# One gathered tile in each of 13 chunks moved to SyncE's DMA queue, one more far tile in each chunk, and node work spread over two turns

### Which function is being tuned?

```python
msg = relu(x[src] + edge_attr @ We + be)              # 412500 x 64
aggr = segment_sum(msg, dst, num_segments=12500)
h = (1.0 + eps_gin) * x + aggr
h = relu(h @ W1 + b1) @ W2 + b2
h = where(h >= 0, h, 0.2 * h)
h = (h - mean(h)) / sqrt(var(h) + 1e-5) * gamma + beta
out = layernorm(x + h)
```

### What does the change do?

1. From the second chunk on, group 1 of a chunk's second turn has one near tile fewer (13 tiles in all). The addresses of its 128 rows are loaded from DRAM into SyncE's registers, and SyncE issues one DMA of 256 bytes for each row into a buffer of its own; the issues are spread over 19 groups before (18 for the first tile), some 7 in a group, after the key of the next far tile. ScalarE copies the buffer to its place in the slot.
2. In the fourth turn of every chunk group 3 has a second far tile too, so a chunk has 36 far tiles and not 35 (13 more in all). There is a sixth key table for it.
3. For this the loops of TensorE, VectorE, GpSimd and SyncE run over chunks, with five turns written out in the body.
4. VectorE's and ScalarE's node work is spread over two turns of the chunk, and the two steps of a normalisation after the square lie in two groups.

```diff
+EARLY, LATE = 3, 5
+EARLY_AT = 3
+HOT_BUFFER = {7: [0, 1, 0, 1, 0, 1, 2], 8: [0, 1, 0, 1, 0, 1, 0, 1]}
+DIRECT_AT, DIRECT, DIRECT_TILE = 1, 1, TG - 2
+DIRECT_FIRST = (TURNS_PER_CHUNK + DIRECT_AT) * TURN + DIRECT
+NDIRECT = len(range(DIRECT_FIRST, NG - 1, TURNS_PER_CHUNK * TURN))
+DIRECT_GROUPS = (TURNS_PER_CHUNK - DIRECT_AT) * TURN - (DIRECT + SLOTS + 1)
...
+        def near_tiles(turn, q):
+            return TG - sum(of == q for of, _ in far_tiles(turn)) - has_direct(turn, q)
...
+        def sp_load_rows(sp, i, first, end):
+
+            _, nodes = nc.values_load_multi_w_load_instructions(
+                direct_src[bass.ds(i, 1), first:end], engines=(mybir.EngineType.SP,),
+                min_val=0, max_val=N - 1)
+            if first == 0 and not isinstance(i, int):
+                sp.wait_ge(direct_placed, i)
+            for k, node in enumerate(nodes):
+                sp.dma_start(direct_rows[first + k:first + k + 1, :], x_be[bass.ds(node, 1), :]).then_inc(direct_loaded, 16)
+
+        def act_place(act, turn):
+
+            i, g, s = direct_index(turn), TURN * turn.n + DIRECT, DIRECT % SLOTS
+            act.wait_ge(direct_loaded, 16 * P * (i + 1))
+            act.wait_ge(rows_added, g + 1)
+            nc.scalar.activation(rows[:, s, DIRECT_TILE * D:(DIRECT_TILE + 1) * D], direct_rows[:],
+                                 ACT.Copy).then_inc(direct_placed, 1)
...
                         for q in range(TURN):
-                            sp_index(sp, turn, q, far=True)
+                            sp_index(sp, turn, q)
                             sp_edge(sp, *at(turn, q, 1))
-                            if q == DOUBLE:
+                            if is_double(turn, q):
                                 sp_far(sp, turn, q, TG - 1)
-                            if q + 1 == DOUBLE:
-                                sp_far(sp, turn, q + 1, TG - 2)
-                            elif not (last and q == TURN - 1):
-                                sp_far(sp, *at(turn, q, 1), TG - 1)
+                            after = at(turn, q, 1)
+                            if has_far(*after):
+                                sp_far(sp, *after, first_tile(*after))
+                            if i is not None:
+                                load_rows(i, groups, nth + q)
...
-                    with pool.Fori(FAR_TURN, TURNS) as turn:
-                        for q in range(TURN):
-                            pool_group(pool, turn, q, far=True)
+                    with pool.Fori(0, NCHUNKS - 2) as c:
+                        for turn in whole_chunk(c):
+                            for q in range(TURN):
+                                pool_group(pool, turn, q)
...
-                def finishing_turn(c, turn):
-                    group(turn, 0)
-                    group(turn, 1)
-                    group(turn, 2)
+                def finishing_turns(c, first, second):
+                    for q in range(3):
+                        group(first, q)
                     dve_leaky(dve, c)
+                    group(first, 3)
                     dve_centre(dve, c, 0)
-                    group(turn, 3)
+                    group(first, 4)
+                    dve_spread(dve, c, 0)
+                    group(first, 5)
                     dve_scaled(dve, c)
-                    group(turn, 4)
+                    group(second, 0)
                     dve_affine(dve, c)
+                    group(second, 1)
                     dve_join(dve, c)
+                    group(second, 2)
                     dve_centre(dve, c, 1)
-                    group(turn, 5)
+                    group(second, 3)
+                    dve_spread(dve, c, 1)
+                    group(second, 4)
                     dve_finish(dve, c)
+                    group(second, 5)
```

More of the change, by code:

```diff
@@ L23 @@
 from contextlib import ExitStack
+from dataclasses import dataclass, replace
 import numpy as np
@@ L70 @@
 PIECE = CX
[L71 to L74, removed]
+EARLY, LATE = 3, 5
+EARLY_AT = 3
+TURNS_PER_CHUNK = 5
+HOT_BUFFER = {7: [0, 1, 0, 1, 0, 1, 2], 8: [0, 1, 0, 1, 0, 1, 0, 1]}
 HOT_BUFFERS = 3
-NEAR_TILES = [TG - sum(of == q for of, _ in FAR_ITEMS) for q in range(TURN)]
-NDOUBLE = TURNS - FAR_TURN
+NLATE = TURNS - FAR_TURN
+EARLY_FIRST = EARLY_AT * TURN + EARLY
+EARLY_STEP = TURNS_PER_CHUNK * TURN
+NEARLY = len(range(EARLY_FIRST, NG - 1, EARLY_STEP))
 FULL = NCLASSES - 1
@@ L110 @@
     (SUMMED, SUMMED2), (CENTRED, CENTRED2), (SQUARED, SQUARED2), (INVERTED, INVERTED2))
+@dataclass(frozen=True)
+class Turn:
+    n: object
+    near: tuple
+    first_far: object = None
+    doubles: tuple = ()
+    early_row: object = None
+    direct: bool = False
+    chunk: object = None
 def build(nc, x, xT, x_chunks, x_classes, src, dst, far_rows, far_cols, edges, consts, We, be, W1, b1, W2, b2,
@@ L258, in filled, with plain @@
         def filled(turn, q):
[L260 to L268, removed]
+            return 2 * turn.n + q // SLOTS + 1
+        def plain(n):
+            return Turn(n, (2 * TG * n,) * SLOTS)
@@ new lines, in far_tiles, with has_direct, next_turn @@
+        def far_tiles(turn):
+            if turn.first_far is None:
+                return []
+            return [(q, t) for q in range(TURN) for t in range(TG - 1 - (q in turn.doubles), TG)]
+        def has_direct(turn, q):
+            return turn.direct and q == DIRECT
+        def near_tiles(turn, q):
+            return TG - sum(of == q for of, _ in far_tiles(turn)) - has_direct(turn, q)
+        def next_turn(turn):
+            near = tuple(turn.near[s] + near_tiles(turn, s) + near_tiles(turn, s + SLOTS) for s in range(SLOTS))
+            n, first_far = turn.n + 1, turn.first_far
+            if first_far is not None:
+                first_far = first_far + len(far_tiles(turn))
+            elif isinstance(n, int) and n == FAR_TURN and turn.doubles is not None:
+                first_far = 0
+            if isinstance(n, int) and n == TURNS:
+                first_far = None
+            return Turn(n, near, first_far, (LATE,))
@@ new lines, in chunk_turns @@
+        def chunk_turns(first, chunk, turns):
+            got = []
+            for i in range(turns):
+                turn = next_turn(got[-1]) if got else first
+                turn = replace(turn, chunk=chunk)
+                if i == EARLY_AT:
+                    turn = replace(turn, doubles=(EARLY, LATE), early_row=NFAR + NLATE + chunk)
+                if i == DIRECT_AT and not (isinstance(chunk, int) and chunk == 0):
+                    turn = replace(turn, direct=True)
+                got.append(turn)
+            return got
@@ new lines, in build, with whole_chunk @@
+        first_chunk = chunk_turns(plain(0), 0, TURNS_PER_CHUNK)
+        second_at = next_turn(first_chunk[-1])
+        second_chunk = chunk_turns(second_at, 1, TURNS_PER_CHUNK)
+        third_at = next_turn(second_chunk[-1])
+        def whole_chunk(c):
+            near = tuple(a + (b - a) * c for a, b in zip(second_at.near, third_at.near))
+            first_far = second_at.first_far + (third_at.first_far - second_at.first_far) * c
+            first = Turn(TURNS_PER_CHUNK * (c + 1), near, first_far, (LATE,))
+            return chunk_turns(first, c + 1, TURNS_PER_CHUNK)
@@ L270, in at, with left_turns, tail_turn, gathers @@
+        def left_turns():
+            first = next_turn(whole_chunk(NCHUNKS - 3)[-1])
+            return chunk_turns(first, NCHUNKS - 1, LEFT_TURNS)
+        def tail_turn():
+            return next_turn(left_turns()[-1])
+        def gathers(turn, q):
+            return 16 * (turn.near[q % SLOTS] + sum(near_tiles(turn, p) for p in range(q % SLOTS, q + 1, SLOTS)))
         def at(turn, q, ahead):
             q += ahead
-            return turn + q // TURN, q % TURN
+            return (turn, q) if q < TURN else (next_turn(turn), q - TURN)
@@ L275, in has_far, with first_tile @@
         def has_far(turn, q):
-            if not isinstance(turn, int):
-                return True
-            return FAR_TURN <= turn < TURNS
+            return turn.first_far is not None
         def is_double(turn, q):
-            return q == DOUBLE and has_far(turn, q)
+            return has_far(turn, q) and q in turn.doubles
+        def first_tile(turn, q):
+            return TG - 2 if is_double(turn, q) else TG - 1
         def pe_sums(pe, turn, q, be_in_rows):
             s, u = q % SLOTS, q % PRES
-            pe.wait_ge(rows_added, TURN * turn + q + SLOTS + 1 - PRES)
+            pe.wait_ge(rows_added, TURN * turn.n + q + SLOTS + 1 - PRES)
@@ L301, in by_row_tile, with dve_rows @@
             return ap.rearrange("p (h r x) -> p h r x", h=HALVES, r=ROW_TILES)
-        def dve_rows(dve, turn, q, far, last=False):
-            g, s = TURN * turn + q, q % SLOTS
+        def dve_rows(dve, turn, q, last=False):
+            g, s = TURN * turn.n + q, q % SLOTS
             dve.wait_ge(win_ready, g + 1)
```

(155 more changed lines are left out.)

124 lines of the change are left out of this document (76 added, 48 removed).

### Where does the old version spend its time?

One profiled execution on the slowest core, in us unless ns is written; L12 is line 12 of the kernel. 1 busy time (PEld: TensorE's weight loads), 2 busy tenths in 40 slices (PEclk: granted clock), 3 DMA queues, 4 the chain that ended last, 5 costly groups with the idle time before them and its releaser, 6 DMA issues.

```text
span 3501.5 us, 65232 instructions
## 1 busy us (share of the span) xinstructions
PE 3237.4 (92%) x21337; PEld 2585.3 (74%) x21337; DVE 2178.0 (62%) x2864; ACT 346.6 (10%) x526; POOL 2626.3 (75%) x2772
## 2 busy tenths in 40 slices
PE   2699999999999999999999999999999999999996
PEld 1477777777777777777777777777777777777775
DVE  6566666656656656656656656556557566566565
ACT  2001001001001001001001011011011011010001
POOL 7777777777777777777777777777777777777775
PEclk9999999999999999999999999999999999999998
DMA  7322222222222222222222222222222222222221
GB/s 184 65 53 50 54 52 56 51 51 57 51 51 56 52 51 56 51 54 52 53 53 53 52 53 53 51 55 53 51 55 54 49 55 53 52 51 55 51 53 41
DMA packets 291752, 196.28 MB, mean 56 GB/s; under 512 B 131066, under 2 KB 244929, under 8 KB 291464
## 3 DMA queue, kind: packets, MB, share of 16 engines
q0 software_dynamic: 88576, 90.88, 14.0%
q1 hardware_dynamic: 196406, 91.83, 10.4%
q10 hardware_dynamic: 6738, 13.16, 1.3%
HBM read 188.96 MB, written 6.64 MB: 56 GB/s over the span
## 4 chain that ended last, share of the span: by engine, by line
PE 26%; DMA 25%; POOL 24%; issue 13%; DVE 9%; SPq 1%; DVEq 1%; POOLq 0%; ACT 0%; ACTq 0%
POOL rows L249 24%; PE far_x L601 22%; DMA rows<-x_be,index 15%; DMA index<-src_groups 9%; DVE far_hot L588 3%; PE pre L294 2%; DVE msg L311 2%; PE win L323 2%; DVE wide_hot L612 1%; DVEq L344 1%; SPq L641 1%; DMA hT<-x_T 1%; PE far_x L603 0%; SPq L635 0%; DVE wide_hot L516 0%
## 5 line engine op out<-in xcount | busy, mean ns | idle before, releaser
L249 POOL DMA_INDIRECT rows<-x_be,index x2672 | 2529.5, 947 | 814.2 <-issue 748.7
L601 PE MATMUL far_x<-x_parts,far_hot 128*128 128x512 f32 x10920 | 2628.1, 397 | 0.0
L601 PEld LDWEIGHTS far_x<-x_parts,far_hot 128*128 128x128 f32 x10920 | 2020.7, 188 | 450.6 <-issue 4.8
L588 DVE TENSOR_TENSOR far_hot<-far_key,dve_const 128x1664 fp32r<-128x1664 int32 x455 | 855.0, 1879 | 0.0
L612 DVE TENSOR_TENSOR wide_hot<-far_x,far_mask 128x512 f32<-128x512 f32 x455 | 312.9, 688 | 641.4 <-PE far_x L603 635.1
L311 DVE TENSOR_TENSOR msg<-pre,rows 128x512 f32<-128x512 f32 x403 | 277.0, 687 | 562.8 <-DMA rows<-x_be,index 525.8
L330 ACT ACTIVATE msg<-msg 128x512 f32<-128x512 f32 x403 | 254.3, 631 | 2694.2 <-DVE msg L311 2694.2
L294 PE MATMUL pre<-We_diag,edge 64*128 64x128 f32 x3224 | 295.0, 303 | 154.6 <-DVE msg L311 154.5
L294 PEld LDWEIGHTS pre<-We_diag,edge 64*128 64x128 f32 x3224 | 216.8, 191 | 265.7 <-DVE msg L311 157.5
L618 DVE TENSOR_REDUCE rows<-wide_hot 128x64 f32<-128x512 f32 x455 | 312.3, 686 | 27.9
L323 PE MATMUL win<-onehot,msg 128*64 128x64 f32 x6448 | 281.9, 231 | 17.1 <-ACT msg L330 10.6
(11 more groups left out here) (74 smaller groups left out, 305.0 us busy)
## 6 DMA issues: line engine op xcount, KB each, us to landing
edge<-edge_groups SPq DMA_DIRECT2D x403, 128.0 KB
rows<-x_be,index POOLq DMA_INDIRECT x2672
far_key<-far_keys SPq DMA_DIRECT2D x455, 64.0 KB
index<-src_groups SPq DMA_DIRECT2D x403, 4.0 KB
x_class<-x_classes ACTq DMA_DIRECT2D x13, 256.0 KB
hT<-x_T ACTq DMA_DIRECT2D x2, 1568.0 KB, 15.0
xc<-x_chunks ACTq DMA_DIRECT2D x14, 224.0 KB
out<-y ACTq DMA_DIRECT2D x14, 224.0 KB, 2.4
```

What stands on the lines that cost most here:

```text
L249: pool.indirect_dma_start(out=rows[:, s, t * D:(t + 1) * D], out_offset=None, in_=of, in_offset=bass.IndirectOffsetOnAxis(ap=index[:, s, t ...
L588: nc.vector.tensor_tensor(far_hot[:, buffer, :, :], far_key[:].unsqueeze(1).to_broadcast((P, NCLASSES, P)), class_nodes.unsqueeze(2).to_br ...
L601: nc.tensor.matmul(far_x[:, bank, :], far_hot[:, buffer, k, :], x_parts[:, part, k * CX:(k + 1) * CX], start=(k == 0 and part == 0), stop= ...
```

### How fast was the old version?

| what | before |
|---|---|
| median of 3 runs | 3506.03 us |
| the profiled execution | 3503.32 us |
| its span | 3501.5 us |
| GpSimd (POOL) busy | 2626.3 us, 75% |
| TensorE (PE) busy | 3237.4 us, 92% |
| VectorE (DVE) busy | 2178.0 us, 62% |
| ScalarE (ACT) busy | 346.6 us, 10% |
| mean granted TensorE clock | 0.995 |
| DMA | 196.28 MB in 291,752 packets, 56 GB/s |

### What happened to the run time?

The kernel now needs 20.2% more time.

| what | before | after |
|---|---|---|
| median | 3505.86 us (4 runs) | 4214.13 us (4 runs) |
| ratio of the times | | 1.202, 95% interval 1.200 to 1.204 |
| span of the profiled execution | 3501.5 us | 4213.1 us |
| TensorE busy | 3237.4 us, 92% | 3539.9 us, 84% |
| GpSimd busy | 2626.3 us, 75% | 2600.4 us, 62% |

The account below looks back on a forecast made before the run. The prediction took GpSimd to bound the kernel, with TensorE just beside it: 3506 us, less 32 for the gathers removed, plus 8 for imperfect fit, gave 3482 us, range 3467 to 3540.

Parts of the forecast that it names:

- GpSimd bounds, and 26 gathers fewer give 32.4 us: GpSimd's gathers set the kernel's time; taking 26 away at 1.248 us each saves 32.4 us, all on the path.
- TensorE nearly becomes a second bound, 8 us off the gain: TensorE, busy 250.3 to 250.6 us of a 253 us chunk, fits imperfectly beside GpSimd; a quarter of the gain, 8 us, lost.
- The turn with two double groups: Fourth turn of a chunk, where TensorE gets two double groups: three slots should absorb it.
- Moved node work and ScalarE's copy are free: The moved node work and ScalarE's copy lie on idle engines; no time was added for them.
- SyncE's sum: SyncE's row fetches 4.1 us, some more for loading registers, old issues 1.8 us: 6 to 8 of a group's 8.5 us.
- The way to the other side: A row costs SyncE over 1 us, keys come late, 0.3 us a group: about 3545 us; slower had chance 0.24.

### Why was the prediction wrong?

The main cause of the measured 4214 us: SyncE, which issues the transfers in order, became the engine that sets the time in 19 of a chunk's 30 groups. Loading and checking the addresses of seven rows from DRAM into its registers took 6.0 us a group and issuing the fetches 2.8 us; with its old issues that is 10.7 us between two far-tile keys (the table rows from which VectorE builds the one-hot of a far tile) where the kernel without the load needs 161.8 / 19 = 8.5 us a group. The keys came late, and VectorE waited 1401 us for them. With as many fetches at addresses computed from the loop's register the kernel took 3473.4 us.

- **GpSimd bounds, and 26 gathers fewer give 32.4 us: right.** With fetches and without the load the time was 3473.4 us, against 3505.7 - 32.4 = 3473.3 us (the interval of the gain is 26 to 39 us).
- **TensorE nearly becomes a second bound, 8 us off the gain: the busy time right, the 8 us too careful.** In the kernel with fetches and without the load TensorE was busy for 250.1 us of a chunk of 253.7 us, and it has 71% of the last chain, but no loss shows: the whole 32 us came. The turn with two double groups costs nothing that shows either.
- **Moved node work and ScalarE's copy are free: consistent, not isolated.** With the direct tile back at GpSimd, and so without the copy, the kernel took 3487.8 us; with the copy and no address load it came out at the full gain.
- **SyncE's sum, 4.1 us of fetches, "some more" for loading registers and 1.8 us of old issues, "it just fits": the step that failed.** The fetches were taken too dear: 0.41 us each, 2.8 us for seven. The load was given next to nothing: "some more" left it about 0 to 2 us of the 6 to 8, and it took 6.0. Of these, 1.04 us are a pointer, 2.9 the values, and the rest register operations and checks, about 0.25 us a value. The trace before had no load from DRAM on SyncE, but it had loads of single values from SBUF, 305 ns on VectorE (median of 403) and 483 ns on SyncE. At these prices 6.7 values are 2.0 to 3.2 us, an estimate, and the sum becomes 7.9 to 9.1 us against 8.5: the load was no small term even by the trace at hand.

```profile
L344 DVEq TENSOR_LOAD <-first_int x403: 299/305/459, 40.3 to 3478.9; - x135
...
L654 SPq TENSOR_LOAD <-flag x1: 483/483/483, 47.7 to 47.7; - x1
```

- **Groups with two keys, and the loop's jump, were left out.** SyncE waits between two keys for the first one's one-hot; in the changed kernel the second key comes 5.0 us after the first (mean of 48), so such a group takes 15.5 us, and there are four of them in the 19. The trace before showed such a pair too:

```profile
1704.44 8.95 SPq L641 DMA_DIRECT2D far_key<-far_keys  x2
```

  With the addresses loaded from SBUF in place of DRAM 14 of the 19 turns took 8.1 us as the mean, inside the 8.5 us, and the kernel still took 3683 us. Its four turns with two keys took 13.6 us each, 20 us over together; the turn with the jump back of the chunk-long loop took 10.9 us, 2 us over; the other 14 were 6 us under; and the 19 groups were 16.65 us over.
- **The way to the other side was the right one, at a tenth of its size.** It named SyncE passing its time per group and the key coming late, and put it at 0.3 us a group, 74 us less 32. The excess was 59.80 / 19 = 3.1 us a group, 743 us in all. Its condition, over 1 us a row with load and check, came true: 8.9 us for seven rows are 1.27 us each. Its sum is 3506 + 74 - 32 = 3548 us and not 3545, and either lies above the range that ended at 3540. A queue that "just fits" by an unmeasured term deserved a wide range and no 0.66 for faster.

The Trainium skill, page "Runtime: NRT & Kernel Launch", section "Instruction fetch mechanics", gives about 200 ns for each register loaded, from HBM, even in bulk. Seven loads would be 1.4 us by it, an estimate from that page. The trace differs, both ways: seven values from DRAM took 2.9 us, 0.42 us each, where they did not begin at a multiple of four, and eight that did took 1.09 us, 0.14 us each. The loads from SBUF, 1.63 us as the median for six or seven values, come near its figure. The measurement decides.

What was not run: the keys on a queue of their own beside the full load, and addresses loaded in parts that begin at multiples of four. That the late key is the link by which SyncE holds the others, and not the late indices (GpSimd waited 382 us for them), rests on the waits and the chain; both come from the same full SyncE.

### What carries over to other kernels?

An engine that only issues transfers has a budget as well: add up everything it does between two transfers that someone waits for, register loads, checks and its own waits in order, and compare it with the time of a group and not with its idle share. Addresses in registers are cheap when they are computed (128 row fetches a chunk cost nothing that shows here) and dear when they are loaded and checked (6.0 us for seven from DRAM, 3.5 us from SBUF). Look at where each load begins before the count is fixed: eight values in one aligned load took less time than six here. Look at the groups with two dependent issues first: an average turn that fits hides them.

### What did the runs show of the hardware that was not expected?

- A load of 6 or 7 values into SyncE's registers took 2892 ns from DRAM (median) and 1632 ns from SBUF; the DRAM form, when its row is chosen by a register, also loads a pointer, 1038 ns.
- Where the values began at a multiple of four, the load was shorter: for seven 1836 ns against 2929 ns from DRAM and 1116 ns against 1642 ns from SBUF (medians), and eight took 1091 ns from DRAM and 731 ns from SBUF. No run changed the beginning alone; the cuts of the list made the cases.
- Row fetches of 256 bytes with the address in a register were issued every 0.41 us, closer together than the index and edge fetches in the trace before (0.61 us), and 1,664 of them cost nothing that shows.
- The granted clock fell from 0.995 to 0.927 where TensorE stood still part of the time, and was back at 0.995 with the direct tile at GpSimd. In the 19 slow groups it was 0.90, in the 11 others 0.96 (window, length, busy us by engine, clock after the fifth engine, of the changed kernel):

```profile
1665.00:1876.00 211.00, 175.43 (x1032) 139.37 (x1031) 97.51 (x126) 11.97 (x19) 116.33 (x124) 0.90 0.18 40
1876.00:1968.00 92.00, 83.47 (x548) 66.68 (x546) 59.65 (x81) 12.37 (x19) 67.27 (x71) 0.96 0.24 56
```

- The jump back of SyncE's chunk-long loop took 2.40 to 2.56 us, once in each of 11 chunks, with some 1,100 instructions in the body; the loop of the kernel before, with 76 in the body, took 0.12 us to jump back. The Trainium skill, page "Runtime: NRT & Kernel Launch", section "Instruction fetch mechanics", says that a taken branch whose target is not in the fetched window stalls until it is fetched, and the two gaps agree with that. In the kernel with fetches alone a jump took as long, and no loss shows. The chain after in order of time:

```profile
1874.13 0.05 SPq L848
1874.18 2.45 issue
1876.64 0.07 SPq L848
```
